# Attention and experts on one core: TensorE's waits that a later count of the same engine implies are left out of the steady batches

**Profile.** How to read it: one execution, slowest core, us unless ns; L and a number is a source line. 1 busy time by engine, 2 the same in 40 slices (tenths; PEclk the granted TensorE clock), 3 DMA queues, 4 the chain that set the end, 5 groups by cost and what they waited for, 6 DMA issues and landing times. The chain is left out here.

```text
span 1499.9 us, 31629 instructions
## 1 busy us (share of the span) xinstructions
PE 1326.4 (88%) x10034; PEld 1122.0 (75%) x10037; DVE 739.8 (49%) x1529; ACT 691.1 (46%) x1228; POOL 719.3 (48%) x570
## 2 busy tenths in 40 slices
PE   4787889999999999959797779999999999969997
PEld 2676777888878787857676658888888878858886
DVE  3666766666676667554856522222222222206666
ACT  2565757777777677733222223333333333313332
POOL 1222534453535353550076766566574765224664
PEclk8898999999999999978898879999999999989998
DMA  6700020202021120052054454535453544233443
GB/s 210 234 2 2 22 71 16 78 21 70 21 70 50 40 71 20 28 141 63 15 179 140 130 197 169 172 137 182 167 182 126 182 169 140 98 99 95 144 141 112
DMA packets 97054, 157.68 MB, mean 105 GB/s; under 512 B 7512, under 2 KB 75096, under 8 KB 96864
## 3 DMA queue, kind: packets, MB, share of 16 engines
q1 hardware_dynamic: 61584, 98.91, 19.8%
q0 software_dynamic: 11008, 33.57, 7.0%
q10 hardware_dynamic: 24400, 24.39, 5.1%
HBM read 103.85 MB, written 52.99 MB: 105 GB/s over the span
## 5 line engine op out<-in xcount | busy, mean ns | idle before, releaser
L1791 POOL TENSOR_TENSOR w_hi<-raw,nought 128x1024 fp32r<-128x1024 f32 x62 | 117.4, 1893 | 153.9 <-DMA raw<-in_rw 143.3
L1931 DVE TENSOR_TENSOR r_prod<-r_U,r_act_g 128x512 f32<-128x512 f32 x84 | 58.1, 692 | 234.4 <-ACT r_act_g L1889 234.4
L708 POOL TENSOR_SCALAR_AFFINE_SELECT A<-A 128x1536 f32<-128x1536 f32 x64 | 100.7, 1574 | 143.4 <-ACT A L642 143.3
L1846 PE MATMUL r_D<-w_down,LG 128*128 x672 | 159.1, 380 | 1.5 <-ACT LG L1903 1.5
L1793 POOL TENSOR_TENSOR w_lo<-raw,w_hi 128x1024 fp32r<-128x1024 f32 x62 | 147.5, 2378 | 4.9
L1889 ACT ACTIVATE r_act_g<-r_G 128x512 f32<-128x512 f32 x84 | 50.2, 597 | 216.1 <-PE r_U L91 216.1
L1846 PEld LDWEIGHTS r_D<-w_down,LG 128*128 128x128 f32 x672 | 121.1, 190 | 15.1 <-issue 2.2
L1217 POOL DMA_INDIRECT slot_rows<-f_sw_raw,f_where x64 | 70.9, 1108 | 93.3 <-DVE f_where L1355 73.5
L688 POOL TENSOR_TENSOR qz<-qT,k_sums 128x512 f32<-128x512 f32 x33 | 42.1, 1275 | 133.1 <-DVE k_sums L769 133.1
L1925 DVE TENSOR_TENSOR x_lo<-r_X,x_hi 128x256 fp32r<-128x256 f32 x84 | 35.6, 424 | 123.0 <-ACT x_hi L1880 122.9
L642 ACT ACTIVATE A<-pS 128x1536 f32<-128x1536 f32 x64 | 92.2, 1441 | 0.0
(11 more groups left out here) (272 smaller groups left out, 3948.2 us busy)
## 6 DMA issues: line engine op xcount, KB each, us to landing
raw<-in_rw SPq DMA_DIRECT2D x64, 512.0 KB, 5.4
w_down<-in_rw SPq DMA_DIRECT2D x32, 512.0 KB, 3.8
slot_rows<-X SPq DMA_DIRECT2D x24, 512.0 KB, 6.2
r_rows<-slot_rows ACTq DMA_DIRECT2D x44, 256.0 KB, 2.9
slot_results<-LG ACTq DMA_DIRECT2D x42, 256.0 KB, 3.0
X<-in_x SPq DMA_DIRECT2D x8, 1024.0 KB, 12.1
f_sw_raw<-h_rows POOLq DMA_DIRECT2D x16, 512.0 KB, 4.5
out<-s_res SPq DMA_DIRECT2D x16, 512.0 KB, 3.1
```

The lines of the kernel that those rows point to most:

```text
L708: pool.affine_select(out=a, in_=a, compare_op=ALU.is_ge, fill=0.0, base=0, pattern=[[0, 12], [1, P]], channel_multiplier=-1).then_inc(s["s ...
L1791: pool.tensor_tensor(w_hi[:, slot, w], raw[k][:, w], nought[:, :].broadcast_to([P, W3]), ALU.add).then_inc(w_lead, 1)
L1846: mm = pe.matmul(pD[:, 0:E], aT[k % 2][:, j, :], w_down[:, bass.ds(slot, 1), j * E:(j + 1) * E].rearrange("p a w -> p (a w)"), start=j == ...
```

**Starting point.**

| what | value |
|---|---|
| median of 3 runs | 1501.42 us (1498.04 to 1505.55) |
| the profiled execution | 1501.54 us, span 1499.9 us |
| TensorE busy over the span | 1326.4 us (88%) |
| VectorE, ScalarE, GpSimd busy | 739.8, 691.1, 719.3 us |
| output projections, first and last start | 63.0 and 641.3 us |
| stretch 310 to 395 us: TensorE busy | 78.18 us of 85, granted clock 1.00 |
| the same stretch: VectorE, ScalarE, GpSimd busy | 56.28, 63.64, 42.92 us |

**Task.**

```python
h = _layernorm(x, axis=-1) * (1 + ca) + sa
qkv = h @ W_qkv.T                      # split into q, k, v, 16 heads of 16
q = (elu(q) + 1.0) * scale
k = elu(k) + 1.0
def step(carry, inp):                  # over chunks of the sequence
    S, Z = carry
    attn = einsum('bhld,bhmd->bhlm', qi, ki) * causal
    num = einsum('bhlm,bhme->bhle', attn, vi) + einsum('bhld,bhde->bhle', qi, S)
    den = attn.sum(-1) + einsum('bhld,bhd->bhl', qi, Z)
    S = S + einsum('bhmd,bhme->bhde', ki, vi)
    Z = Z + ki.sum(axis=2)
out = num / maximum(den, 1e-06)
x = x + ga * (out @ W_out.T)
```

**Patch.** In the steady batches (1 to 7) a wait of TensorE is left out where another wait of TensorE, on a later result of the same producer, stands for it; the batches at the two ends keep most of theirs. The arithmetic and the order of all instructions that compute are the same. In the diff `first` and `last` mark the batches at the ends, and `edge` is either of them.

```diff
-            def x_transpose(b, p):
-                wait(pe, "xn_done", pairs(b, p, 2))
+            def x_transpose(b, p, first=True):
+                if first:
+                    wait(pe, "xn_done", pairs(b, p, 2))
                 wait(pe, "v_out", pairs(b, p - 1))
...
-            def qk(b, p, col, name, free):
-                wait(pe, "hlo", pairs(b, p))
-                wait(pe, *free)
+            def qk(b, p, col, name, free, first=True):
+                if first or name == "q_done":
+                    wait(pe, "hlo", pairs(b, p))
+                if first or name == "k_done":
+                    wait(pe, *free)
...
-            def k_rows(b, p):
-                wait(pe, "k_done_el", pairs(b, p))
+            def k_rows(b, p, first):
+                if first:
+                    wait(pe, "k_done_el", pairs(b, p))
                 wait(pe, "q_parts", pairs(b, p + 1))
...
-                wait(pe, "k_done_el", pairs(b, p))
-                wait(pe, "q_spread", pairs(b, p))
-                wait(pe, "sc_masked", tiles(b, i - 1))
-                wait(pe, "sc_copied", tiles(b, i - 1))
-                wait(pe, "den_out", pairs(b, (i + 1) // 2 - 1))
+                if first or i % 2 == 0:
+                    wait(pe, "k_done_el", pairs(b, p))
+                    wait(pe, "q_spread", pairs(b, p))
+                if first:
+                    wait(pe, "sc_masked", tiles(b, i - 1))
+                    wait(pe, "sc_copied", tiles(b, i - 1))
+                if first or i % 2:
+                    wait(pe, "den_out", pairs(b, (i + 1) // 2 - 1))
...
-            def project(b, i):
-                wait(pe, "wo_ready", b + 1 if i >= 0 else b)
+            def project(b, i, edge):
+
+                if edge or i == 0:
+                    wait(pe, "wo_ready", b + 1 if i >= 0 else b)
                 wait(pe, "olo", tiles(b, i))
-                wait(pe, "x1_done", tiles(b, i - 1))
-                if 4 <= (i + 1) % TB < 4 + PB:
-                    wait(pe, "lg_out", pairs(b - 1 if i >= 0 else b - 2, (i + 1) % TB - 4))
+                if edge:
+                    wait(pe, "x1_done", tiles(b, i - 1))
+                    if 4 <= (i + 1) % TB < 4 + PB:
+                        wait(pe, "lg_out", pairs(b - 1 if i >= 0 else b - 2, (i + 1) % TB - 4))
...
-                wait(pe, "o_done", tiles(b, i - 1))
+                if edge:
+                    wait(pe, "o_done", tiles(b, i - 1))
+                    if i % TB:
+                        wait(pe, "state_out", tiles(b, i - 1))
                 if i % TB:
-                    wait(pe, "state_out", tiles(b, i - 1))
                     for c in range(EC):
                         pe.matmul(pN[:, 0, c, :], S[:, c, :], qT[p % 2][:, c, l], start=c == 0, stop=False, skip_group_check=True)
-                wait(pe, "sc_masked", tiles(b, i))
+                if edge:
+                    wait(pe, "sc_masked", tiles(b, i))
+                    wait(pe, "v_out", pairs(b, i // 2))
                 wait(pe, "sc_selected", tiles(b, i))
-                wait(pe, "v_out", pairs(b, i // 2))
...
-                wait(pe, "krow_out", pairs(b, i // 2))
-                wait(pe, "state_out", tiles(b, i - 1))
+                if edge:
+                    wait(pe, "krow_out", pairs(b, i // 2))
+                    wait(pe, "state_out", tiles(b, i - 1))
```

More of the change, by code:

```diff
@@ L437, in k_rows, with scores @@
                 mm.then_inc(s["krow_done"], 1)
-            def scores(b, i):
+            def scores(b, i, first):
                 p, l = i // 2, slice(i % 2 * P, i % 2 * P + P)
-                wait(pe, "k_done_el", pairs(b, p))
-                wait(pe, "q_spread", pairs(b, p))
-                wait(pe, "sc_masked", tiles(b, i - 1))
-                wait(pe, "sc_copied", tiles(b, i - 1))
-                wait(pe, "den_out", pairs(b, (i + 1) // 2 - 1))
+                if first or i % 2 == 0:
[6 more added lines that the diff above has]
+                    wait(pe, "den_out", pairs(b, (i + 1) // 2 - 1))
                 for c in range(EC):
@@ L479, in spread_denominators, with sums @@
                 mm.then_inc(s["den_spread"], 1)
-            def sums(b, i):
+            def sums(b, i, edge):
                 p, t = (i % TB) // 2, i % 2
                 l = slice(t * P, t * P + P)
-                wait(pe, "o_done", tiles(b, i - 1))
+                if edge:
+                    wait(pe, "o_done", tiles(b, i - 1))
+                    if i % TB:
+                        wait(pe, "state_out", tiles(b, i - 1))
                 if i % TB:
-                    wait(pe, "state_out", tiles(b, i - 1))
                     for c in range(EC):
                         pe.matmul(pN[:, 0, c, :], S[:, c, :], qT[p % 2][:, c, l], start=c == 0, stop=False, skip_group_check=True)
-                wait(pe, "sc_masked", tiles(b, i))
+                if edge:
+                    wait(pe, "sc_masked", tiles(b, i))
+                    wait(pe, "v_out", pairs(b, i // 2))
                 wait(pe, "sc_selected", tiles(b, i))
-                wait(pe, "v_out", pairs(b, i // 2))
                 for c in range(EC):
@@ L528, in body @@
                     if not last:
-                        scores(b, i)
+                        scores(b, i, first)
                         if i % 2 == 0:
-                            x_transpose(b, p + 1)
+                            x_transpose(b, p + 1, first)
                         else:
-                            k_rows(b, p)
+                            k_rows(b, p, first)
                     if not behind(2):
-                        project(b, i - 2)
+                        project(b, i - 2, first or last)
                     if i % 2 and not last:
-                        qk(b, p + 1, E, "k_done", ("krow_out", pairs(b, p)))
+                        qk(b, p + 1, E, "k_done", ("krow_out", pairs(b, p)), first)
                     if i % 2 == 0 and not last:
@@ L540, in body @@
                     if not behind(1):
-                        sums(b, i - 1)
+                        sums(b, i - 1, first or last)
                     if 4 <= i and not first:
@@ L551, in body @@
                             spread_denominators(b, p)
-                            qk(b, p + 1, 0, "q_done", ("h32_done", pairs(b, p + 1)))
+                            qk(b, p + 1, 0, "q_done", ("h32_done", pairs(b, p + 1)), first)
                         else:
```

**After the run.** The kernel now needs 0.96% more time.

The changed kernel takes 1515.82 us (median of 5 runs, 1514.07 to 1516.41) against 1501.42 us: a ratio of 1.0096, 95% interval 1.0072 to 1.0121. It is slower by about 1%, where some 5 us of gain were forecast. In the two profiled executions (spans 1514.2 and 1499.9 us) the last product of the output projection ends at 652.1 us instead of 641.8 us, so the attention accounts for 10.3 us. The routed stage, from its first transpose to the first of the stage behind it, takes 472.7 us instead of 468.2 us, another 4.5 us. The other stages together are 0.6 us shorter.

A forecast was written before the change was run, and what follows sets the result against it. TensorE was taken as nearly always busy in the looped attention batches, the end set by the ring of projection, following products, o_hi and o_lo. About 5 us off 1501.4, mostly from sums, gave 1496 us, between 1482 and 1504.

The forecast's parts named there:

- 5 us for waits in sums: In sums, between groups of TensorE products: about 0.1 us a tile comes back, 5 us over 48 looped tiles.
- nothing outside the attention: In all stages other than the attention: the forecast claimed that nothing changes there.
- The issue gaps ahead of the projection: Ahead of the output projection: 24.9 us under "issue" are TensorE waiting for VectorE's o_lo; almost none is removed.
- the way to the slower side: In the attention: earlier scores move ScalarE's and VectorE's score copies before the projection's needs; 0.2 us a tile lost, 1511 us; slower 0.08.

**Why the prediction was wrong.**

- **The main cause.** The change let the scores of step 2 start 0.05 to 0.06 us behind VectorE's kT, the last result that they wait for, instead of 0.24 us. With them GpSimd's select came 0.21 us ahead of VectorE's copy of 128x16 means instead of 0.03 us, and the copy then took 1.37 us instead of 0.11 us in every looped batch. With nothing but that copy moved 1 us earlier the changed kernel took 1506.3 us instead of 1515.8 us, and its attention, from the first projection to the end of the last, 577.3 us instead of 589.2 us; with nothing but that copy moved one instruction later, into the select, the kernel before took 1509.1 us instead of 1501.7 us, timed beside it.
- **The step that failed.** The forecast, 1496 us, was 1501.4 us less 5 us for waits in sums, with nothing on the other side and nothing outside the attention. The 5 us measured 1.5 us, and three things that stood at nothing in that sum cost more: the copy that the earlier scores drove into the select, the half clock, and the routed stage.
- **How 10.3 us in the attention come about.** A looped batch takes 71.36 us before, 71.10 us with the waits left out and the copy free, 72.28 us with the copy held up and TensorE kept busy so that the clock held, and 73.38 us on average in the changed kernel. Over six batches, those at the ends taken like the four between, that is 1.5 us gained, 7.1 us lost to the late VectorE and 6.6 us lost to 1.2 GHz; the stretch at half clock that the kernel before had in its batch 6 (1.5 us) is counted in it. The sum, 10.7 us, is an estimate; 10.3 us are measured. Not all of the 6.6 us come from the copy: with the copy moved earlier two stretches at half clock were left.
- **The Trainium skill on the copy.** The Trainium skill, page "SBUF — State Buffer", section "Who interferes with whom", states that a VectorE copy can run in a mode that takes the port pair shared with GpSimd, and that whichever of the two issues first holds it for the whole instruction while the other fully blocks. The trace agrees: the copy that came 0.21 us behind the select ended with it, within 0.03 us, and the one that came 0.02 or 0.03 us behind was not held up. Starts of GpSimd's work in the profile are rough: in one batch of the kernel before a copy 0.09 us behind the select's start took 0.11 us, and in the first steady batch of the kernel with the copy later one 0.07 us behind took 1.51 us. So which of the two had the port first is read from the copy's duration, not from the starts.
- **The issue gaps ahead of the projection are really VectorE's o_lo, and won't be removed**: right. The gaps went from 24.9 us put down to "issue" (and 6.1 us to o_lo) to 36.7 us put down to o_lo.
- **About 0.1 us a tile comes back in sums, 5 us in all**: mis-sized. The forecast read it from one distance of 0.62 us between two groups of products in sums. In the looped batches that distance is 0.54 us in 19 tiles and 0.62 us in 22 before, and 0.54 us in 14 and 0.62 us in 20 with two of its three waits gone; it was not the waits' price. What came back is 0.26 us in a batch of eight tiles with the copy free and the clock full (0.21 us against the kernel before with the copy moved likewise), 0.03 us a tile.
- **Scores that start earlier send ScalarE and VectorE to their copies of the scores earlier and lose 0.2 us a tile, 1511 us**, the way to the slower side: it had the trigger, the earlier scores, and missed the engine. Not the order of ScalarE's and VectorE's copies of the scores but GpSimd's earlier select did the harm, in one tile of eight. That 1511 us lie near the measured time is chance. The slower side was given 0.08; the profile before had the select and the copy of the means 0.03 us apart.
- **The clock was left out of the prediction.** Before, the granted clock was 1.00 in the stretch read. Idle time that grew from 0.71 to 1.94 us ahead of the projection of step 3 was followed by 3.41 us at 1.2 GHz in three of the six looped batches of the changed kernel, and in the other three the clock fell in step 2 already, behind an idle time of 0.85 us that had been 0.62 us. Idle time of the latter size alone was not enough to do it each time: with the copy moved earlier it was still 0.84 us, and the clock fell in two batches of six; with the waits of the scores alone put back it was 0.66 us, and the clock fell in the same two. Why it fell in those two was not settled. With spare transposes in that idle time the looped batches had none of those, and the kernel took 1509.0 us.
- **Nothing outside the attention changes**: wrong by 4.5 us. The routed stage's products are the same, but the idle time ahead of the first product behind its loop grew from 1.84 to 5.15 us. In all four kernels with a shorter TensorE program it is 4.6 to 5.3 us, in the three with the waits as before 1.83 or 1.84 us, and with the program filled up to its old length by 128 instructions it is 1.80 us. The Trainium skill, page "Runtime: NRT & Kernel Launch", section "Instruction fetch mechanics", says that instructions are refilled in blocks of 16 KiB, and that a taken branch whose target isn't in the current window of two pages has to wait until the target's page is fetched. The trace agrees in so far as a 16 KB load of instructions starts inside the gap, 0.4 us behind its start before and 0.6 us after; that TensorE waits for this load is not shown. In the changed kernel a second load follows early, 5.7 us behind the first instead of 13.3 us, but it starts 1.1 us behind the end of the gap and so doesn't explain it. What holds TensorE there for 3.3 us more stays open.

**What to carry to other kernels.**

Leaving out waits that are implied is no gain by itself where the engine behind them waits for another engine's result anyway: see in the timeline when that result ends, also where the view of waits says "issue". Before moving the start of anything by some tenths of a microsecond, list the pairs of VectorE and GpSimd instructions that stand close together behind it; a copy from SBUF to SBUF beside a long GpSimd instruction is best put where GpSimd idles by construction. A change of code length on an engine can change an idle gap far behind it (1.8 or 4.6 to 5.3 us here), so compare stage by stage before a gain or a loss is put down to the edit.

**What the runs showed of the hardware.**

A VectorE copy of 16 elements a partition took 0.11 us or 1.37 us by a difference of 0.2 us between two starts, by whether GpSimd's select was under way. Waits that are already met are far from free on TensorE when nothing covers them: three of them left out ahead of the scores brought these 0.18 us closer to the last result that they wait for, 0.06 us a wait, and 256 of them at the start of the kernel, 128 instructions, delayed the first projection by 13.1 us, some 0.05 us a wait, the loading of their code included. In the steady batches most of this is covered: leaving out some 14 waits a tile was worth 0.2 us a batch.
